# First layer of a two-layer kernel: squares, low parts and the x1 steps moved between engines and places

**Profile.** How to read it: one execution, slowest core, us unless ns; L and a number is a source line. 1 busy time by engine, 2 the same in 40 slices (tenths; PEclk the granted TensorE clock), 3 DMA queues, 4 the chain that set the end, 5 groups by cost and what they waited for, 6 DMA issues and landing times. The chain is left out here.

```text
span 1478.1 us, 35077 instructions
## 1 busy us (share of the span) xinstructions
PE 1183.1 (80%) x14065; PEld 718.6 (49%) x14065; DVE 910.7 (62%) x2165; ACT 837.3 (57%) x1361; POOL 386.5 (26%) x324
## 2 busy tenths in 40 slices
PE   6539896478687887878785489999999999999866
PEld 5327675123232333333233246666666666666655
DVE  6760231322777866677656527777777777777764
ACT  1204342277566766766661137677767676767663
POOL 3007001212313222131301003333333333333343
PEclk9999999599798998989895599999999999999998
DMA  9201211000000000000000013222222222222210
GB/s 272 69 2 46 66 33 31 1 1 14 9 6 14 0 13 7 6 12 2 14 6 8 0 64 83 63 63 63 63 63 63 63 63 64 63 63 63 63 35 7
DMA packets 120064, 60.64 MB, mean 41 GB/s; under 512 B 77577, under 2 KB 108659, under 8 KB 119921
## 3 DMA queue, kind: packets, MB, share of 16 engines
q1 hardware_dynamic: 117872, 54.92, 13.3%
q0 software_dynamic: 2048, 3.71, 0.9%
HBM read 33.53 MB, written 25.56 MB: 40 GB/s over the span
## 5 line engine op out<-in xcount | busy, mean ns | idle before, releaser
L963 ACT ACTIVATE probs<-ps 128x1024 f32<-128x1024 f32 x256 | 251.7, 1028 | 39.0 <-PE ps L803 38.4
L817 PE MATMUL ps<-probs,v_aug 128*32 128x512 f32 x1024 | 150.4, 662 | 0.7 <-ACT probs L963 0.7
L1559 POOL TENSOR_TENSOR att<-att,att_mem 128x512 f32<-128x512 f32 x56 | 71.3, 1274 | 245.3 <-DVE att_mem L1623 245.3
L803 PE MATMUL ps<-qk_t 32*128 32x512 f16 x512 | 99.5, 415 | 42.1 <-ACT probs L963 39.6
L1553 POOL TENSOR_TENSOR att<-att_dot,one_less_gate 128x512 f32<-128x512 f32 x64 | 83.8, 1310 | 130.9 <-DVE att_dot L1605 130.9
L803 PEld LDWEIGHTS ps<-qk_t 32*128 32x128 f16 x512 | 23.3, 92 | 184.5 <-ACT probs L963 108.1
L497 ACT ACTIVATE x<-ps,b_t 128x512 f32<-128x512 f32 (+2 forms) x88 | 50.3, 585 | 100.0 <-PE ps L443 98.7
L1500 ACT ACTIVATE prob<-prob 128x512 f32<-128x512 f32 x64 | 40.4, 631 | 116.6 <-DVE prob L1594 116.6
L1489 ACT ACTIVATE att_t<-ps 64x256 f32<-64x256 f32 x256 | 96.6, 377 | 16.6 <-PE ps L1408 11.8
L1480 ACT ACTIVATE k_t<-ps 128x512 f32<-128x512 f32 x64 | 67.1, 1048 | 31.0 <-PE ps L1321 30.6
L830 PE MATMUL ps<-wgu_t,xq_t 128*128 128x352 f32 x128 | 59.9, 602 | 23.1 <-DVE ffn_h L1062 21.2
(11 more groups left out here) (276 smaller groups left out, 2627.5 us busy)
## 6 DMA issues: line engine op xcount, KB each, us to landing
vd<-v_stage SPq DMA_DIRECT2D x64, 256.0 KB, 2.0
v_rows<-vd SPq DMA_DIRECT2D x256, 64.0 KB, 2.5
xs<-zeros SPq DMA_DIRECT2D x1, 2240.0 KB, 10.9
rows<-xs SPq DMA_DIRECT2D x7, 320.0 KB, 5.8
ys<-rows SPq DMA_DIRECT2D x7, 320.0 KB, 2.5
x<-in_L_attn_x SPq DMA_DIRECT2D x8, 256.0 KB, 4.7
x_b<-in_L_attn_x SPq DMA_DIRECT2D x8, 256.0 KB, 2.9
out<-x_all SPq DMA_DIRECT2D x32, 64.0 KB, 2.0
```

Of the source, the lines that this page charges most:

```text
L803: mm = pe.matmul(bank[2 * (m % 2) + k], qk_t[rows_j, g, 1, kb * P:(kb + 1) * P], qk_t[rows_j, g, 0, :], start=True, stop=True)
L817: mm = pe.matmul(bank[4][32 * j:32 * j + 32, :], v_aug[:, kb, g * HG + j, :], probs0[:, (m - 1 + j // 2) % 4, j % 2 * TOK:(j % 2 + 1) * TO ...
L963: act.activation(probs0[:, m % 4, :], ps[:, 2 * (m % 2):2 * (m % 2) + 2, :].rearrange("p a n -> p (a n)"), ACT.Exp, scale=SCALE0).then_inc ...
L1559: g.tensor_tensor(att[:, m % 2], att[:, m % 2], att_mem[:], ALU.add).then_inc(a.att_done, 1)
```

**Old kernel.**

| what | time |
|---|---|
| three runs | median 1486.23 us (1481.14 to 1498.04) |
| the profiled execution | 1479.81 us, span 1478.1 us |
| PE, DVE, ACT, POOL busy in the span | 80%, 62%, 57%, 26% |
| stage 0 | from about 254 to 285.5 us |
| stage 1, stage 2 | 56.5 us, 56.3 us |
| a loop stage (five of them) | 62.5 to 62.8 us |
| in the one from 461.1 to 523.6 us: PE, DVE, ACT, POOL busy | 49.7, 46.4, 43.1, 16.8 us |
| both low parts on POOL, in stage 0 | 4.19 us |
| both high parts on ACT, in stage 0 | 2.00 us |

**Reference program.**

```python
x = L0_attn_x                                   # (8, 512, 128) f32
xn = _layernorm(x)
s = _L0_attn_ref(xn, ...)                       # layer 0: attention, 16 heads of 8
g = _silu(_L0_ffn_ref(xn, ...))                 # top-1 mixture of 8 experts
x = x + s * g                                   # "x1" in the kernel
xn = _layernorm(x)
s = _L1_attn_ref(xn, ...)                       # segments of 64 with a memory
g = _silu(_L1_ffn_ref(xn, ...))                 # fp4 quantised feed-forward
x = x + s * g

# inside _L0_attn_ref
h = (x - mu) / jnp.sqrt(var + EPS_LN) * ln_w + ln_b
qkv = h @ qkv_w.T + qkv_b
q = q / jnp.maximum(jnp.linalg.norm(q, axis=-1, keepdims=True), EPS_NORM)
k = k / jnp.maximum(jnp.linalg.norm(k, axis=-1, keepdims=True), EPS_NORM)
attn = jax.nn.softmax(jnp.einsum('bhqd,bhkd->bhqk', q, k) * scale, axis=-1)
out = jnp.einsum('bhqk,bhkd->bhqd', attn, v)
return x + out @ out_w.T + out_b
```

**Modification.** POOL's square of q and k becomes an activation of ACT at step 21. POOL's two low parts (value less high part) become subtractions of DVE, one ahead of the rounding of the quantised x1 and one after it. The three instructions that make x1, and its moments, stand between DVE's four q, k, v copies instead of behind them and behind the norm chain. The high parts move from steps 27 and 28 to 25 and 26. DVE's last step of the feed-forward, where there is a `prev`, moves behind the division for the quantised form. POOL computes the reciprocal deviation of x1 ahead of the scaling of q and k.

```diff
@@ -745,6 +745,7 @@
         HQ_AT = (17, 20, 21)
         HQ_BANK = (7, 6, 7)
         GATE_UP_AT = (2, 4, 6, 8)
+        SQUARES_AT = 21
 
         def part_views(a):
 
@@ -979,12 +980,15 @@
                             act.wait_ge(s.gu_done, i + 1)
                             act.activation(ffn_t[:, i * INTER:(i + 1) * INTER], bank[6][:, 0:INTER], ACT.Tanh,
                                            scale=0.5).then_inc(s.gtanh_done, 1)
+                        if m == SQUARES_AT and nxt is not None:
+                            act.wait_ge(s.qkv_kept, 2 * TT)
+                            act.activation(flat_n, flat_qk, ACT.Square).then_inc(s.squared, 1)
                         if m == 27 and prev is not None:
                             act.wait_ge(s.xn1_turned, 1)
                             act.activation(xn1_t_all[:, bass.ds(prev * TOK, TOK)], bank[7], ACT.Copy).then_inc(s.xn1_t_done, 1)
-                        if 27 <= m < 29 and nxt is not None:
-
-                            a = m - 27
+                        if 25 <= m < 27 and nxt is not None:
+
+                            a = m - 25
                             act.wait_ge(s.scaled, 1)
                             if attn and a == 0:
                                 act.wait_ge(s.qk_turned, GROUPS0)
@@ -1019,20 +1023,13 @@
                         g.wait_ge(s.xn_in, 1)
                         g.tensor_tensor(of_batch(xn_all, nxt), xn_b[:], out_b[:].unsqueeze(1).to_broadcast([P, TT, DIM]),
                                         ALU.add).then_inc(s.xn_biased, 1)
-                        g.wait_ge(s.qkv_kept, 2 * TT)
-                        g.tensor_tensor(flat_n, flat_qk, flat_qk, ALU.mult).then_inc(s.squared, 1)
-                        g.wait_ge(s.rnorm_done, 1)
-                        g.tensor_tensor(flat_n.rearrange("p (h d) -> p h d", d=HD0), flat_qk.rearrange("p (h d) -> p h d", d=HD0),
-                                        rnorm[:].unsqueeze(2).to_broadcast([P, 2 * TT * HEADS0, HD0]), ALU.mult).then_inc(s.scaled, 1)
                     if prev is not None:
                         g.wait_ge(s.var_c, 1)
                         g.tensor_tensor(rstd[:, 1, :], var_eps[:, 1, :], neg_half[:], ALU.pow).then_inc(s.rstd_c, 1)
                     if nxt is not None:
-                        g.wait_ge(s.scaled, 1)
-                        for a in range(2):
-                            src, high, low = part_views(a)
-                            g.wait_ge(s.high_done, a + 1)
-                            g.tensor_tensor(low, src, high, ALU.subtract).then_inc(s.low_done, 1)
+                        g.wait_ge(s.rnorm_done, 1)
+                        g.tensor_tensor(flat_n.rearrange("p (h d) -> p h d", d=HD0), flat_qk.rearrange("p (h d) -> p h d", d=HD0),
+                                        rnorm[:].unsqueeze(2).to_broadcast([P, 2 * TT * HEADS0, HD0]), ALU.mult).then_inc(s.scaled, 1)
                     if prev is not None:
 
                         g.wait_ge(s.gathered, 16 * TT)
@@ -1076,6 +1073,12 @@
                         v.wait_ge(s.dtanh_done, 1)
                         v.scalar_tensor_tensor(of_batch(ffn_all, prev2).rearrange("p a d -> p (a d)"), ffn[:], 1.0, bank[6],
                                                ALU.add, ALU.mult).then_inc(s.ffn_done, 1)
+
+                    def low_part(a):
+                        if nxt is not None:
+                            src, high, low = part_views(a)
+                            v.wait_ge(s.high_done, a + 1)
+                            v.tensor_tensor(low, src, high, ALU.subtract).then_inc(s.low_done, 1)
 
                     if attn:
                         keep_qk(0)
@@ -1108,18 +1111,26 @@
                     if attn:
                         norm_o(v, 0, before)
                     if nxt is not None:
-                        for i in range(TT):
-                            keep_qkv(i)
+                        keep_qkv(0)
                     if prev is not None:
-
                         v.wait_ge(s.tanh_done, 1)
                         v.scalar_tensor_tensor(tanh0[:], tanh0[:], 1.0, moe[:], ALU.add, ALU.mult).then_inc(s.x1_steps, 1)
                         v.wait_ge(s.x1_steps, 1)
                         v.wait_ge(s.s0_done, 1)
                         v.scalar_tensor_tensor(tanh0[:], tanh0[:], 0.5, s0[:], ALU.mult, ALU.mult).then_inc(s.x1_steps, 1)
+                    if nxt is not None:
+                        keep_qkv(1)
+                    if prev is not None:
                         v.wait_ge(s.x1_steps, 2)
                         v.wait_ge(s.x_in, 16)
                         v.tensor_tensor(x1[:], tanh0[:], x_b[:], ALU.add).then_inc(s.x1_done, 1)
+                    if nxt is not None:
+                        keep_qkv(2)
+                    if prev is not None:
+                        v.wait_ge(s.x1_done, 1)
+                        moments_of(v, 1, x1, s.stats_c, s.moments_c, s.var_c)
+                    if nxt is not None:
+                        keep_qkv(3)
                     if nxt is not None:
 
                         n = [0]
@@ -1145,16 +1156,19 @@
                     if attn:
                         norm_o(v, 1, before + 1)
                     if prev is not None:
-                        v.wait_ge(s.x1_done, 1)
-                        moments_of(v, 1, x1, s.stats_c, s.moments_c, s.var_c)
                         v.tensor_copy(of_batch(x1_all, prev), x1[:]).then_inc(s.x1_kept, 1)
-                    if prev2 is not None:
+                    if prev2 is not None and prev is None:
                         finish_ffn()
                     if prev is not None:
                         normalise(v, 1, x1, xn1, s.rstd_c, s.xn1_done)
                         v.wait_ge(s.xn1_done, TT)
                         quantise_divide(v, xn1[:].rearrange("p a d -> p (a d)"), xq[:], qmax_x[:], qscale_x[:], qrecip_x[:], s.xq_done)
+                        if prev2 is not None:
+                            finish_ffn()
+                    low_part(0)
+                    if prev is not None:
                         quantise_round(v, xq[:], xq_p[:], qscale_x[:], s.xq_done)
+                    low_part(1)
                     if attn:
                         norm_o(v, 2, before + 2)
             nc.all_engine_barrier(sems_to_clear=s_range)
```

**Predicted.** Layer 0 was taken as stages closed by barriers, each worth what its last chain saves. Savings of 16 us (five loop stages), 4 and 2.5, less a loss of 1, gave about 21 us: 1466 us, range 1456 to 1478.

**Effect.** Change in run time: -3.3%.

The changed kernel took 1430.16 us (median of four runs, 1428.88 to 1433.05), the kernel before beside it 1484.55 us (1481.14 to 1498.04). The ratio is 0.9667, 95% interval 0.9633 to 0.9700: 3.3% faster. That is some 50 us (50.3 between the two profiled executions, 54.4 between the medians), more than twice the 21 us of the forecast and outside its range.

A forecast was written before the change was run, and what follows sets the result against it.

The forecast's parts named there:

- The last part of a loop stage: In each loop stage, quantised x1 comes near 515 instead of 519.7 and the last copy near 518.2 instead of 521.51.
- The front of a loop stage: In each loop stage before the down projection, ScalarE's added square pushes step 25 back by 1.1 us.
- ScalarE idle from 498.5 us on: In a loop stage, ScalarE squares q and k from about 498.5 to 499.6, where it idled before the change.
- 16 were forecast: Five loop stages of 62.7 us each save 3.3 us apiece, 16 in all.
- 0.7 us ahead of the quantised x1: On VectorE, the feed-forward finish of 0.7 us goes ahead of the rounding that gives the quantised x1.
- Stage 0's 2.5 us: The opening stage of layer 0, one serial chain, saves about 2.5 us.
- Stage 2 was to save 4: The layer 0 stage just before the loop stages, without a feed-forward, saves perhaps 4 us.
- Stage 1 was to lose 1: Paced by ScalarE, which waits 1.54 us for scaled q and k, then with two more exponentials behind; loses about 1 us.

**Why the prediction was wrong.**

The forecast was 1466 us, about 21 us less; measured were 1430 us, some 50 less. The direction and the mechanism of a stage's last part were right, the sum was too small by more than half.

**The main cause.** In the five loop stages VectorE's chain (norms of q and k, normalised x1, quantised x1) ended each stage. It ran beside GpSimd's subtractions for the low parts, and two of its instructions took 1.8 us and 1.8 to 2.0 us more there than alone. Taking these subtractions to VectorE, with the high parts early enough for them, brought by itself 1.7% (1454.9 us against 1478.4), half of the gain. The second cause is that x1 and its moments no longer stand in that chain: putting them back cost 14 us. The squares' move to ScalarE brought nothing that could be told in the whole call (1432.7 us without it). The parts do not add up: putting the low parts alone back on GpSimd cost 36 us, and of that only 3.9 us stand in the last parts of the loop stages. 22.9 us stand in their fronts (from a stage's start to the down projection), where TensorE ran longer at the low clock.

**The last part of a loop stage: right.** The prediction had the time from the down projection to the last copy shrink by 4.4 us (20.0 to 15.6). It shrank from 20.1 to 15.5 on average, 23.0 us over five stages, nearly half of the whole gain. With the low parts alone moved it shrank by 2.7 us, as was expected of that kernel.

**The front of a loop stage: the step that failed.** The prediction said that the square would push the steps back by 1.1 us, and otherwise put the front's change at nothing. The square pushed the down projection by only 0.36 us (40.43 to 40.79 us in fronts at full clock). The prediction had ScalarE idle from 498.5 us on; its row shows the idle time, 1.22 us, just ahead of that. After the change the square began 0.5 us sooner in the stage than forecast, so half of it fell into that idle time. And the front was not fixed. In four of five loop stages before, TensorE ran two stretches at a mean clock of about 0.7, which cost 2.3 us (42.7 against 40.4); after the change such stretches stand in only two of five, at 1.0 and 1.5 us. The prediction read the one stage before that has no slow spell and took it for all. It also measured stages between misplaced marks, 62.7 us for each, where four take 64.7 to 65.0; that difference would have shown it. Together 28.0 us were gained in five stages where 16 were forecast. Of these 12 us more, 6.7 are the clock of the fronts, 3.7 the smaller push and 1.0 the last parts; the rest is rounding.

**Stages that were left out.** Stages 8 and 9, which prepare no next batch, were not in the sum and gave 6.3 us. In stage 9 the feed-forward's finish had held VectorE idle for 6.1 us until the tanh of the down projection; behind the normalisation it holds nothing that comes next, and the stage's last part falls from 14.4 to 11.0 us. The prediction saw this move only as 0.7 us ahead of the quantised x1. One gate and up projection of stage 9 also ran at full clock only after the change (1.45 us against 2.71). Another 4.5 us are from the last stage and the second layer, whose instructions the change leaves as they were. 2.55 us of them are one down projection, the same 24 matmuls in both:

```profile
847.34 5.49 PE L935 MATMUL ps<-wd_t,hq_t 128*128 128x128 f32 x24 [0.68 <-ACT hq_t L996]
```

```profile
801.52 2.94 PE L936 MATMUL ps<-wd_t,hq_t 128*128 128x128 f32 x24 [0.68 <-ACT hq_t L1000]
```

**The small terms.** Stage 0's 2.5 us were right (2.6, leaving out 0.6 that it began earlier). Stage 2 was to save 4 and saved 7.6: a wait of 5.99 us for the normalised x1 was cut to 2.21 and one of 1.91 for the quantised one is gone, 5.7 us together. Over the whole stage TensorE spent 6.9 us at the low clock in place of 17.3. Stage 1 was to lose 1 and gained 0.7. ScalarE's wait for the scaled q and k grew there from 1.54 to 2.21 us, as forecast in its direction; where the gain comes from was not traced.

**What stays open.** Why TensorE's clock falls in some fronts and not in others. One theory was that TensorE's idle time in its waits for the normalised and the quantised x1 causes it. It was refuted: in the kernel before, with both waits filled with transposes so that 0.3 us remained, all five loop stages still had a slow spell in the front, and the call took 1482.6 us beside 1481.0. With the low parts on GpSimd in the changed kernel the fronts took 43.0 to 47.3 us, and eight filler transposes took away about a third of that run's extra time (1465.7 to 1454.5 us). So the clock's share of the 28 us in the loop stages is measured in one execution of each kernel, about 6.7 us (four fronts with 2.3 us each before; 1.0 and 1.5 us after), but no one wait that was tried causes it. Other executions of the kernel before took 1470 to 1487 us, with mean clocks of 0.923 to 0.909, so the share differs between executions. Of the 4.5 us behind stage 9, the 1.9 in the second layer were not traced.

**What to carry to other kernels.**

Look for instructions of the bottleneck engine that take several times their usual time, and at what another engine runs meanwhile: work moved onto the busy engine can shorten its chain if it removes such a neighbour. Look again after the change, as the new order can make new neighbours. Price a repeated stage from all its instances, cut at one and the same instruction, before one of them is read in detail; where they differ by 2 us with the same instructions, look at the granted clock. An in-order engine that waits for another engine's late result should have its independent work put ahead of that wait. The first and last stages need rows of their own: here the longest waits stood in stage 2 (5.99 us) and stage 9 (6.1 us).

**What the runs showed of the hardware that was not expected.**

- Beside GpSimd subtractions of 128x1024, a VectorE instruction of 0.43 us took 2.24 us and one of 0.69 us took 2.67 us. Each ended 0.3 to 0.6 us after GpSimd's own instruction had. The same low part took 1.22 us on VectorE and 2.1 to 2.7 on GpSimd, so the move cost VectorE less time (two of 1.22) than the stretching had (3.8 us).
- A plain copy was stretched as well: VectorE's copy of x1 took 1.92 us beside GpSimd's scaling of q and k, and 0.41 us alone.
- The same sixteen transposes took 1.07 us at full clock (2.4 GHz) and 1.89 us in a slow spell (the granted clock is 0.50 there, 1.2 GHz). The Trainium skill, "TensorE: Matmul & The Clock Gate", section "What's actually happening", ties the clock to how busy the engine has been of late. Both levels are in these traces; but twenty transposes more in the last wait left the first 6 us of the next front at a mean clock of 0.72 in four of five stages.
- Slow spells can repeat from stage to stage: in three successive loop stages of the kernel before they stand at the same distance from the stage's start, and in three successive ones of the changed kernel there are none in the front. When the low parts went back to GpSimd, 1.0 us of tail came with 4.6 us of front per stage. So a change of a tail can come with a change of the next front several times its size; that the one causes the other is not shown.
